# Another order of the spare uses and value products in the attention slots of a four-layer hybrid block

## The chip, the cores and the metric

The kernel runs on one core of one Trainium2 chip. The metric is the device time of one execution in microseconds. Before the change it was 2904.85 us, the median of three runs (2904.3 to 2906.27 us).

## The reference

The input x has 16 batches of 512 tokens with 128 features, in float32. Four layers follow each other, each added to x behind a layer norm: an attention with a relative position bias, a mixture of eight experts, an attention without bias, and the same mixture again.

```python
x = x + _L0_attn_a_ref(_layernorm(x), Wq, bq, Wk, bk, Wv, bv, Wo, bo, rel_bias)
x = x + _L0_ffn_ref(_layernorm(x), gate_w, w1, b1, w2, b2)
x = x + _L0_attn_b_ref(_layernorm(x), Wqkv, bqkv, Wout, bout)
x = x + _L0_ffn_ref(_layernorm(x), gate_w, w1, b1, w2, b2)
```

An attention has 16 heads of 8 features. For every batch and head it computes the scores of 512 queries against 512 keys, adds the bias (first attention only), takes the softmax over the keys and multiplies by the values; the heads together are multiplied by the output matrix.

```python
scores = jnp.einsum('bhqd,bhkd->bhqk', q * scale, k)
scores = scores + position_bias * 8.0          # first attention
attn = jax.nn.softmax(scores, axis=-1)
ctx_out = jnp.einsum('bhqk,bhkd->bhqd', attn, v)
return ctx_out @ Wo + bo
```

## The kernel before

The four layers run one behind the other: the first attention (its tensors begin with aa_), an expert phase (f_), the second attention (ab_), an expert phase. Both attentions are built by the same function, `attention_phase`; the change is in it and in the tables that it reads.

**Steps and stages.** The attention is a pipeline over the 16 batches. In step s four stages run together, on four batches: "front" for batch s + 2 (norm, transposition, q and k), "A" for batch s + 1 (the row maxima of the scores, and v), "B" for batch s (scores, exponentials, value products) and "tail" for batch s - 1 (end of the heads, output product, sum). Steps run from -2 to 16; steps -2, -1, 0 and 13 to 16 are written out, 1 to 12 run in a loop of two. At the ends some stages are off: step 0 has no tail, step 14 no front, step 15 no front and no A.

**Slots.** Each step has 16 slots, one for a head of stage B. Every engine runs through the slots in its own program, and semaphores tie them. In a slot TensorE makes:

- four score products (L580), one for each tile of 128 keys, c = 0 to 3. They alternate between the two banks of b_ps; product n waits until the exponential of product n - 2 has read its bank (`exp_done`, L579).
- the strip products of stage A (L564): four in four row groups of the array, for one tile of four heads, into the four banks of a_ps. The first and the third wait for VectorE's maxima of the slot before (`max_taken`, L562).
- the value products (L550) of four heads with one tile of keys, over exponentials of an earlier quad of slots; they add up in o_ps.
- in some slots one spare use (L588 to L590): transpositions or projections that all write the one bank `spare`. Each waits until the reader of the use before it has released the bank (`spare_free`, L481).

ScalarE makes four exponentials in a slot (L659) and, at places (slot, c) of the table SCALAR_SIDE behind the exponential of tile c, the side work: reads of the spare bank and the splitting of q and k in bfloat16 terms. At the start of slots 4 and 12 it copies o_ps (`keep_heads`, L645). VectorE takes the row maxima in two halves (L817) and behind both of them does what VECTOR_SIDE has for this slot: the negated maxima (L755, max_lo and max_hi), the end of the heads (L769, L774), the sum with x and its statistics (y.0 to y.2). GpSimd normalizes, splits the maxima (`split_max`), makes the rests of q and k, and in the first attention multiplies the exponentials by a band table (L739, L741), head by head; the value products there wait for the bands (L540). SyncE stores and loads q, k and the maxima through DRAM, in one queue.

The order within a slot of TensorE before: score product 0, strips, score product 1, spare use, score product 2, value products (in slots 0, 4, 8 and 12 behind product 3), score product 3.

Of the kernel before, what the change touches and what calls it, by code (L numbers as in the profile page):

```python
# [14 lines left out]
TILES = SEQ // P  # L15
HEADS, HEAD_DIM = 16, 8
GROUPS, GROUP = 4, 4
# [145 lines left out]
class Norm:  # L163
# [40 lines left out]
SLOTS = HEADS  # L204

SPARE_USES = [
    (0, "max_hi", "B"), (2, "xT", "front"), (3, "q", "front"), (5, "k", "front"), (6, "heads1", "tail"),
    (8, "max_lo", "A"), (9, "v", "A"), (10, "outT", "tail"), (12, "y", "tail"), (14, "heads0", "B"),
]


SCALAR_SIDE = [
    (2, 1, "xT", "front"), (3, 1, "q", "front"), (3, 2, "q_high", "front"), (4, 1, "q_mid", "front"),
    (5, 1, "k", "front"), (5, 2, "k_high", "front"), (6, 1, "k_mid", "front"), (9, 1, "v", "A"),
    (10, 1, "outT", "tail"),
]
VECTOR_SIDE = [
    (0, "max_hi", "B"), (6, "heads1", "tail"), (8, "max_lo", "A"), (12, "y.0", "tail"), (13, "y.1", "tail"),
    (14, "heads0", "B"), (15, "y.2", "tail"),
]  # L220

REST_SLOTS = {3: 0, 5: 1}
LAST_PART_SLOTS = {4: 0, 6: 1}


def active(stage, s):
# [19 lines left out]
def attention_phase(nc, sems, tag, x_sb, mv_all, rstd, ident, w_dram, rel_bias):  # L246
# [4 lines left out]
    with ExitStack() as ctx:  # L251
# [150 lines left out]
        with nc.Block() as block:  # L402
# [75 lines left out]
            def _(pe):  # L478
# [90 lines left out]
                def step(st, par, on):  # L569
                    for slot in range(SLOTS):  # L570
                        if on("A") and slot == 0:
                            pe.wait_ge(strip_loaded, st.at(lambda s: 16 * per_strip * (s + 2)))
                        if on("B") and slot % half == 0:
                            pe.wait_ge(stack_loaded[slot // half], st.at(lambda s: 16 * per_half * (s + 1)))
                            pe.wait_ge(max_stored[slot // half], st.at(lambda s: 16 * PARTS * (s + 1)))
                        for c in range(TILES):
                            if on("B"):

                                wait(pe, exp_done, st.at(lambda s: HEADS * TILES * s + TILES * slot + c - 1))  # L579
                                nc.tensor.matmul(b_ps[:, c % 2, :],  # L580
                                                 k_stack[0:B_ROWS, slot, c * P:(c + 1) * P],
                                                 q_stack[0:B_ROWS, slot, :],
                                                 start=True, stop=True).then_inc(b_full, 1)

                            if c == 0 and on("A"):
                                maxima_scores(st, par, slot)
                            if c == 1:
                                for at, what, stage in SPARE_USES:  # L588
                                    if at == slot and on(stage):
                                        spare_use(st, what, par)  # L590
                            if c == (TILES - 1 if slot % GROUP == 0 else 2):
                                value_products(st, par, on, slot)

                steps(pe, step)

            @block.scalar
# [71 lines left out]
            def _(pool):  # L668
# [49 lines left out]
                def step(st, par, on):  # L718
                    for slot in range(SLOTS):
                        if on("front") and slot == 0:  # L720
                            normalize(st)
                        if on("front") and slot == 10:
                            add_bias(st)
                        if on("B") and slot == 1:
                            split_max(st, 1)
                        if on("A") and slot == 9:
                            split_max(st, 0)
                        if on("front") and slot in REST_SLOTS:
                            rests(st, REST_SLOTS[slot])
                        if on("front") and slot in LAST_PART_SLOTS:  # L730
                            last_part(st, LAST_PART_SLOTS[slot])
                        if biased and on("B"):
                            pool.wait_ge(exp_done, st.at(lambda s: TILES * (HEADS * s + slot + 1)))
                            flat = probs[:, slot % (2 * GROUP), :, :].rearrange("p c q -> p (c q)")
                            diagonal = SEQ + P
                            first = flat[:, 0:(TILES - 1) * diagonal].rearrange("p (c q) -> p c q", q=diagonal)
                            first = first[:, :, 0:BAND]
                            table = band[:, slot:slot + 1, :].broadcast_to([P, TILES - 1, BAND])
                            nc.gpsimd.tensor_tensor(first, first, table, ALU.mult)  # L739
                            final = flat[:, (TILES - 1) * diagonal:(TILES - 1) * diagonal + P]  # L740
                            nc.gpsimd.tensor_tensor(final, final, band[:, slot, 0:P],  # L741
                                                    ALU.mult).then_inc(band_done, 1)
# [901 lines left out]
```

## Time and profile before

| | before |
|---|---|
| median of three runs | 2904.85 us |
| the profiled execution | 2904.85 us, span 2903.0 us |
| TensorE products busy | 2326.5 us (80%) |
| VectorE busy | 1769.6 us (61%) |
| ScalarE busy | 1739.7 us (60%) |
| GpSimd busy | 1315.2 us (45%) |
| exponentials of the second attention | 574.6 us, 160.3 us idle ahead of them |
| exponentials of the first attention | 574.6 us, 203.6 us idle ahead of them |

Busy times are sums over the whole span, in which the two attentions take about 850 and 810 us, so a share says little on one stage. The idle time ahead of a group is read with its releaser: it names the instruction whose end set the waiting one free.

### The profile page before, as it was taken

The page shows a single profiled execution, that of the slowest core. Times are in us where ns is not written, and L with a number is a line of the kernel's source. Part 1 is how long each engine was busy: PE and PEld are TensorE (multiplying, and loading weights), DVE is VectorE, ACT ScalarE, POOL GpSimd, SP SyncE. Part 2 cuts the span into 40 slices and gives each one's busy share as a digit, 9 for nine tenths or more (in the row PEclk, how much of TensorE's full clock was granted, in tenths as well). Part 3 has the DMA queues.
Part 4 walks back from the last instruction along what each step waited for, and adds up shares of the span by engine and source line. Part 5 has one row for each costly group of instructions (what it writes and reads, how often), then busy time and mean ns, then how long its engine had stood idle before and what let it go on. Part 6 is the DMA issues. An engine that isn't in the chain of part 4 may idle for free. (4 is left out here: it accounts for less than half of the span.)

```text
span 2903.0 us, 56217 instructions
## 1 busy us (share of the span) xinstructions
PE 2326.5 (80%) x14892; PEld 1142.6 (39%) x14893; DVE 1769.6 (61%) x3240; ACT 1739.7 (60%) x3947; POOL 1315.2 (45%) x1535
## 2 busy tenths in 40 slices
PE   1389998999999865999724999999999987498983
PEld 0122222222222255888721222222222226488873
DVE  4477787787778263223465788788888845322234
ACT  0167777777777613566411787878788772255641
POOL 1257777777776537470652121212222101747156
PEclk9999999999999957999965899999999996699997
DMA  7443543543544022232324344453545412223234
GB/s 196 110 93 79 129 101 81 131 94 86 127 93 94 17 84 89 84 113 59 93 52 118 80 123 108 95 128 86 133 93 131 100 34 76 79 90 108 68 86 120
DMA packets 335248, 280.43 MB, mean 97 GB/s; under 512 B 47288, under 2 KB 318488, under 8 KB 335128
## 3 DMA queue, kind: packets, MB, share of 16 engines
q1 hardware_dynamic: 318760, 245.60, 33.9%
q0 software_dynamic: 16384, 33.59, 3.7%
q8 instruction: 47, 0.77, 0.1%
q14 instruction: 57, 0.47, 0.1%
HBM read 153.20 MB, written 123.95 MB: 95 GB/s over the span
## 5 line engine op out<-in xcount | busy, mean ns | idle before, releaser
L817 DVE TENSOR_REDUCE aa_row_max<-aa_a_ps 128x2 f32<-128x1024 f32 x512 | 601.8, 1219 | 201.4 <-PE aa_a_ps L564 193.7
L817 DVE TENSOR_REDUCE ab_row_max<-ab_a_ps 128x2 f32<-128x1024 f32 x512 | 601.8, 1219 | 167.8 <-PE ab_a_ps L564 163.2
L659 ACT ACTIVATE aa_probs<-aa_b_ps 128x512 f32<-128x512 f32 x1024 | 574.6, 599 | 203.6 <-PE aa_b_ps L580 198.3
L659 ACT ACTIVATE ab_probs<-ab_b_ps 128x512 f32<-128x512 f32 x1024 | 574.6, 599 | 160.3 <-PE ab_b_ps L580 153.9
L1365 ACT ACTIVATE f_hiddenT<-f_up_ps,f_small_cols 128x128 f32<-128x128 f32 x1192 | 340.0, 368 | 228.3 <-PE f_down_ps L1320 214.1
L739 POOL TENSOR_TENSOR aa_probs<-aa_probs,aa_band 128x576 f32<-128x576 f32 x256 | 359.6, 1405 | 182.6 <-ACT aa_probs L659 182.6
L580 PE MATMUL aa_b_ps<-aa_q_stack,aa_k_stack 99*128 99x512 bf16 x1024 | 368.7, 395 | 53.5 <-ACT aa_probs L659 31.9
L580 PE MATMUL ab_b_ps<-ab_q_stack,ab_k_stack 99*128 99x512 bf16 x1024 | 366.5, 392 | 54.7 <-ACT ab_probs L659 32.1
L1240 POOL DMA_INDIRECT f_row_space<-results_dram,f_slot_of x256 | 243.9, 953 | 306.3 <-DMA results_dram<-f_ys 229.8
L1311 PE MATMUL f_up_ps<-f_xsT,f_w_now 128*128 128x128 f32 x2384 | 341.4, 288 | 25.0 <-DVE f_w_now L1511 22.3
L1311 PEld LDWEIGHTS f_up_ps<-f_xsT,f_w_now 128*128 128x128 f32 x2384 | 303.2, 199 | 43.1 <-issue 26.0
L1320 PE MATMUL f_down_ps<-f_w,f_hiddenT 128*128 x2384 | 316.1, 276 | 3.5 <-ACT f_hiddenT L1365 3.5
L1222 POOL DMA_INDIRECT sorted_dram<-f_row_space,f_slot_of x256 | 248.8, 972 | 147.5 <-issue 77.4
L550 PE MATMUL aa_o_ps<-aa_probs,aa_v_pairs 128*18 128x512 f32 x2048 | 274.8, 610 | 25.9 <-POOL aa_probs L741 24.4
L1320 PEld LDWEIGHTS f_down_ps<-f_w,f_hiddenT 128*128 128x128 f32 x2384 | 291.4, 193 | 4.7 <-issue 4.7
L1517 DVE TENSOR_TENSOR f_ys<-f_down_ps,f_b_rows 128x128 f32<-128x128 f32 x298 | 86.3, 289 | 318.1 <-PE f_down_ps L1320 316.3
L550 PE MATMUL ab_o_ps<-ab_probs,ab_v_pairs 128*18 128x512 f32 x2048 | 270.0, 600 | 0.7 <-ACT ab_probs L659 0.7
L580 PEld LDWEIGHTS aa_b_ps<-aa_q_stack,aa_k_stack 99*128 99x128 bf16 x1024 | 89.8, 97 | 415.4 <-ACT aa_probs L659 320.7
L580 PEld LDWEIGHTS ab_b_ps<-ab_q_stack,ab_k_stack 99*128 99x128 bf16 x1024 | 89.9, 97 | 412.6 <-ACT ab_probs L659 326.9
L1511 DVE COPY f_w_now<-f_w 128x512 f32 x298 | 127.9, 431 | 197.5 <-issue 100.8
L695 POOL CAST ab_max_parts<-ab_max_negated 32x128 bf16<-32x128 f32 x32 | 8.9, 279 | 427.3 <-DVEq L759 381.2
L1358 ACT COPY f_xsT<-f_xT_ps 128x128 f32<-128x128 f32 x298 | 82.6, 277 | 158.9 <-PE f_xT_ps L1303 110.4
(245 smaller groups left out, 2300.6 us busy)
## 6 DMA issues: line engine op xcount, KB each, us to landing
f_xs<-sorted_dram SPq DMA_DIRECT2D x298, 64.0 KB
results_dram<-f_ys SPq DMA_DIRECT2D x298, 64.0 KB
aa_q_parts_dram<-aa_q_parts SPq DMA_DIRECT2D x48, 384.0 KB
aa_k_stack<-aa_k_parts_dram SPq DMA_DIRECT2D x96, 192.0 KB
aa_q_stack<-aa_q_parts_dram SPq DMA_DIRECT2D x96, 192.0 KB
ab_q_parts_dram<-ab_q_parts SPq DMA_DIRECT2D x48, 384.0 KB, 7.1
ab_k_stack<-ab_k_parts_dram SPq DMA_DIRECT2D x96, 192.0 KB
ab_q_stack<-ab_q_parts_dram SPq DMA_DIRECT2D x96, 192.0 KB
```

The lines of the kernel that those rows point to most:

```text
L550: last = nc.tensor.matmul(o_ps[32 * j:32 * j + PAIR_COLS, :], v_pairs[which][:, c, first:first + PAIR_COLS], probs[:, h % (2 * GROUP), c, ...
L580: nc.tensor.matmul(b_ps[:, c % 2, :], k_stack[0:B_ROWS, slot, c * P:(c + 1) * P], q_stack[0:B_ROWS, slot, :], start=True, stop=True).then_ ...
L659: nc.scalar.activation(probs[:, slot % (2 * GROUP), c, :], b_ps[:, c % 2, :], ACT.Exp).then_inc(exp_done, 1)
L739: nc.gpsimd.tensor_tensor(first, first, table, ALU.mult)
L817: nc.vector.reduce_max(by_head[:, GROUP * g + 2 * i:GROUP * g + 2 * i + 2, c], a_ps[:, 2 * i:2 * i + 2, :], AX.X).then_inc(max_taken, 1)
L1222: nc.gpsimd.indirect_dma_start(out=xs_dram[c % 2], in_=x_norm[:, CHUNK_START[c] + t, :], in_offset=None, out_offset=bass.IndirectOffsetOnA ...
L1240: nc.gpsimd.indirect_dma_start(out=result(c, i, t), out_offset=None, in_=ys_dram[c % 2], in_offset=bass.IndirectOffsetOnAxis(ap=slots(c, i ...
L1311: last = nc.tensor.matmul(up_ps[:, parity, span], w1_now[:, parity, span], xsT[:, parity, :], start=True, stop=True)
L1320: last = nc.tensor.matmul(down_ps[:, parity, 0:EMBD], hiddenT[:, parity, f * P:(f + 1) * P], w2_sb[:, bass.ds(e, 1), f, :].rearrange("p o ...
L1365: last = nc.scalar.activation(hiddenT[:, parity, span], up_ps[:, parity, span], ACT.Relu, bias=b1_cols[:, bass.ds(e, 1), f])
L1511: nc.vector.tensor_copy(w1_now[:, parity, :], w1_sb[:, bass.ds(e, 1), :].rearrange("p o n -> p (o n)")).then_inc(w1_ready, 1)
L1517: nc.vector.tensor_tensor(ys[:, buffer, :], down_ps[:, parity, 0:EMBD], b2_rows[:, bass.ds(e, 1), :].rearrange("p o n -> p (o n)"), ALU.ad ...
```

## The change

The table of the spare uses gives nine of ten uses another slot or place in the order, and TensorE makes a spare use at the end of its slot, no longer behind score product 1. The strips go from behind score product 0 to behind product 1, the value products from behind product 2 to behind product 1 (in slots 0, 4, 8 and 12 they stay behind product 3). The places where ScalarE, VectorE and GpSimd read what the spare uses make move with them.

```diff
 SPARE_USES = [
-    (0, "max_hi", "B"), (2, "xT", "front"), (3, "q", "front"), (5, "k", "front"), (6, "heads1", "tail"),
-    (8, "max_lo", "A"), (9, "v", "A"), (10, "outT", "tail"), (12, "y", "tail"), (14, "heads0", "B"),
+    (1, "xT", "front"), (2, "max_hi", "B"), (3, "q", "front"), (5, "k", "front"), (6, "heads1", "tail"),
+    (7, "v", "A"), (8, "outT", "tail"), (9, "max_lo", "A"), (10, "y", "tail"), (13, "heads0", "B"),
 ]
 SCALAR_SIDE = [
-    (2, 1, "xT", "front"), (3, 1, "q", "front"), (3, 2, "q_high", "front"), (4, 1, "q_mid", "front"),
-    (5, 1, "k", "front"), (5, 2, "k_high", "front"), (6, 1, "k_mid", "front"), (9, 1, "v", "A"),
-    (10, 1, "outT", "tail"),
+    (2, 0, "xT", "front"), (4, 0, "q", "front"), (4, 2, "q_high", "front"), (5, 2, "q_mid", "front"),
+    (6, 0, "k", "front"), (6, 2, "k_high", "front"), (8, 0, "k_mid", "front"), (8, 2, "v", "A"),
+    (9, 0, "outT", "tail"),
 ]
 VECTOR_SIDE = [
-    (0, "max_hi", "B"), (6, "heads1", "tail"), (8, "max_lo", "A"), (12, "y.0", "tail"), (13, "y.1", "tail"),
-    (14, "heads0", "B"), (15, "y.2", "tail"),
+    (3, "max_hi", "B"), (7, "heads1", "tail"), (10, "max_lo", "A"), (11, "y.0", "tail"), (12, "y.1", "tail"),
+    (13, "y.2", "tail"), (14, "heads0", "B"),
 ]
-REST_SLOTS = {3: 0, 5: 1}
-LAST_PART_SLOTS = {4: 0, 6: 1}
+REST_SLOTS = {5: 0, 7: 1}
+LAST_PART_SLOTS = {6: 0, 9: 1}
...
-                            if c == 0 and on("A"):
+                            if c == 1 and on("A"):
                                 maxima_scores(st, par, slot)
-                            if c == 1:
-                                for at, what, stage in SPARE_USES:
-                                    if at == slot and on(stage):
-                                        spare_use(st, what, par)
-                            if c == (TILES - 1 if slot % GROUP == 0 else 2):
+                            if c == (TILES - 1 if slot % GROUP == 0 else 1):
                                 value_products(st, par, on, slot)
+                        for at, what, stage in SPARE_USES:
+                            if at == slot and on(stage):
+                                spare_use(st, what, par)
...
-                        if on("B") and slot == 1:
+                        if on("B") and slot == 3:
                             split_max(st, 1)
-                        if on("A") and slot == 9:
+                        if on("A") and slot == 11:
                             split_max(st, 0)
```

TensorE's program in slot 3 of step 13 of the first attention, before (aa_b_ps are score products, aa_a_ps strips, aa_o_ps value products, the aa_spare row is the projection q; the first score product is the last of slot 2 together with product 0 of slot 3):

```order
L580 MATMUL aa_b_ps<-aa_q_stack,aa_k_stack 128x512 [waits aa_exp_done] x2
L564 MATMUL aa_a_ps<-aa_k_strip,aa_q_strip 128x512 [waits aa_max_taken]
L564 MATMUL aa_a_ps<-aa_k_strip,aa_q_strip 128x512
L564 MATMUL aa_a_ps<-aa_k_strip,aa_q_strip 128x512 [waits aa_max_taken]
L564 MATMUL aa_a_ps<-aa_k_strip,aa_q_strip 128x512
L580 MATMUL aa_b_ps<-aa_q_stack,aa_k_stack 128x512 [waits aa_exp_done]
L512 MATMUL aa_spare<-aa_x_normT,aa_w 128x512 [waits aa_spare_free]
L580 MATMUL aa_b_ps<-aa_q_stack,aa_k_stack 128x512 [waits aa_exp_done]
L550 MATMUL aa_o_ps<-aa_probs,aa_v_pairs 18x512 x4
```

The same slot after the change, from max_hi (L498), the spare use that now ends slot 2, to the first score products of slot 4:

```order
L498 MATMUL aa_spare<-ident,aa_row_max 32x128 [waits aa_spare_free,aa_max_taken]
L580 MATMUL aa_b_ps<-aa_q_stack,aa_k_stack 128x512 [waits aa_exp_done] x2
L564 MATMUL aa_a_ps<-aa_k_strip,aa_q_strip 128x512 [waits aa_max_taken]
L564 MATMUL aa_a_ps<-aa_k_strip,aa_q_strip 128x512
L564 MATMUL aa_a_ps<-aa_k_strip,aa_q_strip 128x512 [waits aa_max_taken]
L564 MATMUL aa_a_ps<-aa_k_strip,aa_q_strip 128x512
L550 MATMUL aa_o_ps<-aa_probs,aa_v_pairs 18x512 x4
L580 MATMUL aa_b_ps<-aa_q_stack,aa_k_stack 128x512 [waits aa_exp_done] x2
L512 MATMUL aa_spare<-aa_x_normT,aa_w 128x512 [waits aa_spare_free]
L580 MATMUL aa_b_ps<-aa_q_stack,aa_k_stack 128x512 [waits aa_exp_done] x2
```

Score products now stand in pairs, strips and value products directly behind each other, and the projection stands between the last pair of its slot and the first of the next.

VectorE's program before, from the statistics of y in slot 15 to the negated maxima max_hi (L755) in slot 0 of the next step:

```order
L795 BN_AGGR aa_mv<-aa_stats 128x2 [waits aa_stats_ready]
L795 BN_AGGR aa_mv<-aa_stats 128x2 x3
L798 COPY mv_all<-aa_mv 128x8 [waits aa_mv_ready]
L817 TENSOR_REDUCE aa_row_max<-aa_a_ps 128x2 [waits aa_a_full,aa_mv_kept]
L817 TENSOR_REDUCE aa_row_max<-aa_a_ps 128x2 [waits aa_a_full]
L755 TENSOR_SCALAR aa_max_negated<-aa_spare 32x128 [waits aa_spare_full,aa_max_chain]
```

After the change (line numbers one lower), from the end of the heads in slot 14 to the maxima of slot 4:

```order
L773 TENSOR_TENSOR aa_heads_out<-aa_spare,aa_recip 128x4x32
L816 TENSOR_REDUCE aa_row_max<-aa_a_ps 128x2 [waits aa_a_full] x2
L816 TENSOR_REDUCE aa_row_max<-aa_a_ps 128x2 [waits aa_a_full,aa_mv_kept]
L816 TENSOR_REDUCE aa_row_max<-aa_a_ps 128x2 [waits aa_a_full] x7
L754 TENSOR_SCALAR aa_max_negated<-aa_spare 32x128 [waits aa_spare_full,aa_max_chain]
L816 TENSOR_REDUCE aa_row_max<-aa_a_ps 128x2 [waits aa_spare_free,aa_a_full]
```

The negated maxima now stand behind the eight maxima of slots 0 to 3, so behind both of slot 3, the slot at whose end TensorE asks for the spare bank again.

## Rows read from the trace of the kernel before

**Rows 1.** Costliest groups: busy us, mean ns of one, idle before and releaser.
```profile
L659 ACT ACTIVATE ab_probs<-ab_b_ps 128x512 f32<-128x512 f32 x1024 | 574.6, 599 | 160.3 <-PE ab_b_ps L580 153.9
```

**Rows 2.** Copies of v by tile, thirteen steps: duration min/median/max, first, last start.
```profile
L619 ACT COPY ab_v_pairs<-ab_spare x13: 653/662/664, 1682.6 to 2286.7; 128x512 f32<-128x512 f32 x13
L619 ACT COPY aa_v_pairs<-aa_spare x13: 653/653/662, 242.1 to 888.1; 128x512 f32<-128x512 f32 x13
```

**Rows 3.** Busy us by engine, clock, DMA share, GB/s; thirteen ab steps.
```profile
1653.00:2306.00 653.00, 614.24 (x3817) 183.38 (x3818) 533.92 (x645) 528.56 (x974) 136.94 (x193) 1.00 0.46 111
```

**Rows 4.** Timeline, ab, slots 6 to 8: start us, us, engine, line, [idle <-releaser].
```profile
2076.22 0.62 ACT L608 ACTIVATE ab_k_parts<-ab_rest 128x512 bf16<-128x512 f32 x1
2076.74 0.59 ACT L659 ACTIVATE ab_probs<-ab_b_ps 128x512 f32<-128x512 f32 x1
2077.26 0.61 PE L580 MATMUL ab_b_ps<-ab_q_stack,ab_k_stack 99*128 99x512 bf16 x2
2077.40 0.35 DVE L769 RECIPROCAL ab_recip<-ab_spare 128x32 f32<-128x32 f32 x1
2077.69 1.08 ACT L659 ACTIVATE ab_probs<-ab_b_ps 128x512 f32<-128x512 f32 x2 [0.36 <-PE ab_b_ps L580]
2077.78 0.49 DVE L774 TENSOR_TENSOR ab_heads_out<-ab_spare,ab_recip 128x128 f32<-128x128 f32 x2
2077.80 0.40 PE L564 MATMUL ab_a_ps<-ab_k_strip,ab_q_strip 24*128 24x512 bf16 x4
2078.23 2.36 DVE L817 TENSOR_REDUCE ab_row_max<-ab_a_ps 128x2 f32<-128x1024 f32 x2
2078.34 0.88 PE L580 MATMUL ab_b_ps<-ab_q_stack,ab_k_stack 99*128 99x512 bf16 x2
2079.15 1.05 PE L550 MATMUL ab_o_ps<-ab_probs,ab_v_pairs 128*18 128x512 f32 x8
2080.14 0.60 PE L580 MATMUL ab_b_ps<-ab_q_stack,ab_k_stack 99*128 99x512 bf16 x2
2080.56 1.08 ACT L659 ACTIVATE ab_probs<-ab_b_ps 128x512 f32<-128x512 f32 x2 [0.71 <-PE ab_b_ps L580]
2080.67 0.40 PE L564 MATMUL ab_a_ps<-ab_k_strip,ab_q_strip 24*128 24x512 bf16 x4
```

**Rows 5.** Timeline of TensorE in aa, strips and the score product behind.
```profile
603.33 0.39 PE L564 MATMUL aa_a_ps<-aa_k_strip,aa_q_strip 28*128 28x512 bf16 x4
603.66 0.39 PE L580 MATMUL aa_b_ps<-aa_q_stack,aa_k_stack 99*128 99x512 bf16 x1
```

**Rows 6.** Timeline in ab: projection q in slot 3, negated maxima in slot 8.
```profile
2064.92 0.34 PEld L512 LDWEIGHTS ab_spare<-ab_x_normT,ab_w 128*128 128x128 f32 x2
2065.07 1.02 PE L512 MATMUL ab_spare<-ab_x_normT,ab_w 128*128 128x512 f32 x2
2065.93 0.38 PE L580 MATMUL ab_b_ps<-ab_q_stack,ab_k_stack 99*128 99x512 bf16 x1
...
2083.38 0.27 DVE L755 TENSOR_SCALAR ab_max_negated<-ab_spare 32x128 f32<-32x128 f32 x1
```

**Rows 7.** Groups of GpSimd in aa, columns as in rows 1.
```profile
L739 POOL TENSOR_TENSOR aa_probs<-aa_probs,aa_band 128x576 f32<-128x576 f32 x256 | 359.6, 1405 | 182.6 <-ACT aa_probs L659 182.6
L741 POOL TENSOR_TENSOR aa_probs<-aa_probs,aa_band 128x128 f32<-128x128 f32 x256 | 116.6, 455 | 0.0
L710 POOL TENSOR_TENSOR aa_rest<-aa_proj,aa_k_parts 128x512 f32<-128x512 f32 x16 | 18.5, 1158 | 43.9 <-ACT aa_k_parts L603 43.9
```

**Rows 8.** The copy of mv_all by line, columns as in rows 2.
```profile
L798 DVE COPY mv_all<-aa_mv x16: 172/1140/1275, 262.9 to 1022.3; 128x8 f32 x12, 128x8 f32<-128x8 f32 x4
L798 DVE COPY mv_all<-ab_mv x16: 170/172/173, 1703.2 to 2414.5; 128x8 f32 x12, 128x8 f32<-128x8 f32 x4
```

**Rows 9.** Two stretches in slots 3 to 6 of aa, columns as in rows 3.
```profile
652.00:655.00 3.00, 1.39 (x7) 0.28 (x3) 2.36 (x2) 3.00 (x7) 3.00 (x4) 0.96 0.00 0
655.00:662.00 7.00, 6.88 (x25) 1.34 (x25) 2.36 (x2) 3.11 (x6) 2.77 (x3) 0.53 0.00 0
```

## What was predicted, before the result was known

> **What bounds the kernel now.** I read first where ScalarE's exponentials wait, then the length of a step, then one slot instruction by instruction. The group of exponentials in the second attention (ab) has 574.6 us of work and 160.3 us of idle time ahead of it, 153.9 us of that ended by TensorE's score products [rows 1]: ScalarE waits for TensorE, and TensorE in turn stands until an exponential has emptied one of the two banks. A step (one batch) is the distance of two copies of v: (2286.7 - 1682.6)/12 = 50.34 us in ab and (888.1 - 242.1)/12 = 53.83 us in the first attention, aa [rows 2]. In 653 us of ab no engine is full: TensorE 614, VectorE 534, ScalarE 529 us, at a granted clock of 1.00 [rows 3]. So a step is a chain of waits between the three, and its price is read slot by slot. The change leaves the two expert phases alone.
>
> I name a slot's score products B0 to B3, the four strip products A, the four value products PV. In a slot of ab without a spare use [rows 4], B3 and the next slot's B0 start as a pair at 2077.26 (0.61 us for two against 0.39 for one, so 0.22 to 0.23 apart), A at 2077.80 (0.54 behind the first of the pair, 0.31 behind B0), B1 at 2078.34, B2 0.49 later (0.88 for the two), PV at 2079.15 (0.32 behind B2), the next pair at 2080.14. PV to the next B is 0.99 us; a B gives its exponential 0.43 us after its start; exponentials follow 0.49 us apart and last 0.59; B1 starts 0.05 after the end of the one at 2077.69. ScalarE stands 0.71 us once in the slot, behind PV. The slot takes 2080.14 - 2077.26 = 2.88 us. VectorE starts its two maxima 0.43 us after A and needs 2.36 us.
>
> **The change part by part.** No arithmetic is added or removed; three TensorE groups move, and with them the reads by ScalarE, VectorE and GpSimd.
>
> *A goes behind B1, PV directly behind A.* Before, A had a gap of its own between B0 and B1; now A and PV stand in one gap. With time 0 at B1's start: A 0.31; the next B after an A follows 0.33 later (603.33 to 603.66 [rows 5]), and I take the same for PV: 0.64; B2 0.64 + 0.99 = 1.63; B3 1.85; their exponentials start at 2.06 and 2.55, the last ends at 3.14; the next B1, which needs that bank, starts at 3.20. A plain slot costs 3.20 instead of 2.88. The distance from A to PV is in no row: it can lie between 0 (PV beside A) and 0.42 (0.33 and the 0.1 us by which other groups follow a B later than a B does); I take the nearest row, 0.33.
> In the Trainium skill, "TensorE: Matmul & The Clock Gate", section "Part 3: Packing small matmuls — row/col tiling", a weight load overlaps running products only where its row groups are others. PV loads all 128 rows, so by that rule 0 would not be reached and the slot would stay near 3.20. The trace agrees so far as 0.31 (B to A) and 0.33 (A to B) stand against 0.22 (B to B).
>
> *Slots 0, 4, 8, 12 keep PV behind B3.* B0 is there at -0.22, its exponential ends at 0.80 if the slot before ended on a PV or a spare use, else at 0.53; without sides B2 0.64, B3 1.08, PV 1.40, next B0 2.39, next B1 2.61: slot 0 costs 2.61. In slot 12 ScalarE copies o_ps first (counted as a side, 0.52, part of it in its stand): 3.04. Slot 1 pays 0.27 back: VectorE finishes slot 0's maxima at 0.31 + 0.43 + 2.36 = 3.10, and slot 1's third strip waits for it until 3.19 instead of 2.92: 3.47.
>
> *Spare uses at the end of the slot.* Behind B3 (1.85) a use starts at 2.08. xT, max_hi, heads1, max_lo, heads0 are over before the next B0 can go (2.71), and cost nothing; ScalarE's stand and TensorE's own wait cover them. Three uses find the bank still taken, because its reader on VectorE comes behind both maxima of the same slot:
> - slot 3: max_hi is read at 3.10 and takes 0.27 [rows 6]; q then starts 0.08 (2080.59 to 2080.67, A after a maximum [rows 4]) and 0.15 (its weights, 2064.92 to 2065.07 [rows 6]) later, about 3.62; the next B follows 0.86 behind q (2065.93), B1 0.22 later: 4.70.
> - slot 7: heads1's reads take 2077.40 to 2078.27, 0.87 [rows 4]; v starts at 4.22, and with 0.89 (q's 0.86 and its slightly longer products) and 0.22 the slot costs 5.33.
> - slot 10: y behind max_lo, 3.62 + 0.89 + 0.22 = 4.73.
> Everything behind the waiting product stands with it: B0 and B1 of the next slot, so ScalarE, so the next A and VectorE. In the old order each reader had a slot to itself.
>
> *ScalarE's sides.* Behind an exponential a side costs 0.52 (2076.22 to 2076.74). Behind exponential 0 it lies in the gap of A and PV and is free. Behind exponential 2 it delays number 3 and so the next B1: slots 5 and 6 cost 3.20 + 0.52 = 3.72. In slot 4 q's read holds exponential 1 until about 1.3; it ends at 1.9, B3 follows at 1.95, PV 0.32 later at 2.27, the next B0 at 3.25, B1 at 3.48. In slot 8 k_mid does the same with 0.52: B3 1.87, PV 2.19, outT 3.18; its four transposes, half of q's 0.86 by an estimate, put the next B0 at 3.62 and B1 at 3.85.
>
> Step of ab: 2.61 + 3.47 + 3.20 + 4.70 + 3.48 + 3.72 + 3.72 + 5.33 + 3.85 + 3.20 + 4.73 + 3.20 + 3.04 + 3 x 3.20 = 57.9 us.
>
> *In aa GpSimd comes in.* A band costs 1.405 + 0.455 = 1.86 us [rows 7]. Slot 15's last exponential ends at 3.14, its band at 5.05, that is 1.85 in slot 0, where quad 3's PV would start at 1.40: 0.45. Slot 4's last exponential ends at 3.40, its band at 5.3, q's rest (1.16 [rows 7]) at 6.46, that is 2.98 in slot 5, where q_mid would start at 2.55: 0.48 with the semaphore. The copy of mv_all (L798), now in slot 13, takes 1.14 us against 0.17 in ab [rows 8]; of the 0.97 more some 0.2 fit beside 2 x 2.36 us of maxima in two slots of 3.20, and 0.78 make the strips of slot 15 late. Sum 59.6 us.
> By "SBUF — State Buffer", section "Who interferes with whom", in the Trainium skill, VectorE's copy and GpSimd lock each other out for a whole instruction. By that rule L798 can cost 0.17 where GpSimd is idle and up to 1.5 us behind a fresh band, 0 to 1.2 us in this term; 1.14 of the row lies within, and I keep it.
>
> *The clock.* Where TensorE was busy 1.39 us in a stretch of 3, the granted clock fell to 0.53 in the next 7 us [rows 9], the lower of its two levels for most of that. aa's 53.83 us hold such stretches, ab's none. The three new stands are 1.6 to 2.1 us long. I count one low stretch per step: 3.4 us long it costs at most half of that, 1.7 us; I take 1.3, since TensorE isn't the bound all the time (an estimate; bounds 0 and three times 1.7).
>
> Sum: ab 57.9 + 1.3 - 50.34 = +8.9, aa 59.6 + 1.3 - 53.83 = +7.1, together 16.0 in each of the 13 steps that run all stages, 208 us. Step 0 has no tail (no stand in slots 7 and 10, -3.7): +8.6 over both attentions. Step 14 has no front: without q's stand (1.5) and the sides of slots 4, 5, 6 and 8 (0.4 + 0.5 + 0.5 + 0.8) it is some 3.7 shorter than a full one; counted as step 0: +8.6. Step 15 has no A, its plain slots 2.88 and the leading ones 2.61, about -1.5 each, -3. Start of each attention: max_lo is two slots later in a step that only runs A, +2 each at most. 208 + 8.6 + 8.6 - 3 = +222 us. The profiled execution took 2904.85 us, 2903.0 of it span, and is the median run itself: 2904.85 + 222 = about 3126 us.
>
> **The rivals.**
> - *PV runs beside A* (gap 0 instead of 0.33). For it: the four A run at once. Against: the exposed 0.1 us at each change of shape. Nine plain slots get 0.32 back, 2.9 a step over 28 steps: 3126 - 81 = 3045 us. 12%.
> - *The spare bank is free in time*: VectorE gets its side work done before the product asks. For it: VectorE is busy in only 534 of 653 us [rows 3]. Against: its read stands behind both maxima in program order. Without the three stands, 1.5 + 2.13 + 1.53 = 5.2 a step, and without the low clock 1.3, over 28 steps: -182, 2944 us. 7%.
> - *The clock falls at every stand*: 2.6 more a step, +73: 3200 us. 16%.
> - *Faster: pairs of full banks take ScalarE through the gap*, so that the 0.71 us stand goes and a plain slot falls to 2.88 - 0.71 = 2.17. For it: two exponentials wait at each gap, where only one waited behind PV. Against: the gap is 1.63 + 0.43 long and two exponentials are 1.08. It decides from 2.35 a slot down (9 x 0.85 = 7.6 makes up for the stands in ab). At 2.17 nine slots give 9.3 a step: ab 48.6, aa 50.3, -5.3 over 13 steps: about 2835 us. 2%.
>
> **How the numbers follow.** Forecast 62% at 3126, own range 3085 to 3165 (0.1 us more or less in A to PV, 0 to 2 low stretches). The rest as given, and 1% that all cancels. What can be told from no change is 0.2%, 6 us: faster 0.02, same 0.01, slower 0.97. The range 3030 to 3205 leaves out the second and the last rival and the outer halves of the others.
>
> **What would show it.** In the profile after: v copies 57 to 62 us apart; q, v and y products (L512 in slot 3, L508, L527) with waits that end at VectorE's max_negated or heads_out, about 1.5, 2.1 and 1.5 us; PV 0.3 us behind A; exponentials waiting for score products some 1.0 us in a plain slot; a granted clock under 1.00 in ab. The prediction is wrong if those products start without VectorE's release, if the plain slot stays at 2.9, or if the clock is low over whole steps.

## The result, and the profile after

The changed kernel takes 3097.91 us, the median of four runs (3097.76 to 3098.3), against 2905.56 us for the kernel before on the same chip (four runs, 2904.3 to 2907.3). The ratio is 1.0662, with an interval from 1.0643 to 1.068: slower by 192 us. The profiled execution took 3099.42 us, 3097.6 of them its span, so 194.6 more than the profiled execution before; the forecast was 222 more.

From the profile's page, the costliest groups (busy us, mean ns of one, idle time ahead and its releaser); the second row answers to [rows 1]:

```profile
L658 ACT ACTIVATE aa_probs<-aa_b_ps 128x512 f32<-128x512 f32 x1024 | 566.4, 598 | 319.7 <-PE aa_b_ps L580 317.2
L658 ACT ACTIVATE ab_probs<-ab_b_ps 128x512 f32<-128x512 f32 x1024 | 566.4, 598 | 305.7 <-PE ab_b_ps L580 303.2
```

The exponentials cost what they did; ScalarE's idle time ahead of them in ab nearly doubled, from 160.3 to 305.7 us, and TensorE's score products still end it. The copies of v by tile (durations, first and last start) and one window over twelve steps of ab (us, busy time of TensorE's products, its weight loads, VectorE, ScalarE, GpSimd, then granted clock, DMA share, GB/s) answer to [rows 2, 3]:

```profile
L618 ACT COPY ab_v_pairs<-ab_spare x13: 648/668/673, 1767.0 to 2464.6; 128x512 f32<-128x512 f32 x13
...
L618 ACT COPY aa_v_pairs<-aa_spare x13: 664/668/672, 246.6 to 953.7; 128x512 f32<-128x512 f32 x13
...
1767.00:2464.00 697.00, 581.21 (x3528) 166.31 (x3527) 495.05 (x601) 478.81 (x900) 127.67 (x181) 0.98 0.40 96
```

A step is now (2464.6 - 1767.0)/12 = 58.13 us in ab, where it was 50.34, and (953.7 - 246.6)/12 = 58.93 us in aa, where it was 53.83. Over 13 steps that makes 101 + 66 us of the 195; the remaining 28 lie in the steps at the ends. No engine got more work: TensorE makes 294 products in a step of ab, before and after. The busy share of TensorE's products in the window fell from 94% to 83%.

Two things make the steps longer. The first is in every plain slot, one that neither a spare use nor side work lengthens. TensorE and ScalarE in ab, slots 14 and 15 (start, duration, engine, line, [idle time and releaser]); it answers to [rows 4]:

```profile
2019.45 0.39 PE L564 MATMUL ab_a_ps<-ab_k_strip,ab_q_strip 24*128 24x512 bf16 x4
...
2019.78 1.05 PE L550 MATMUL ab_o_ps<-ab_probs,ab_v_pairs 128*18 128x512 f32 x8
...
2020.77 0.60 PE L580 MATMUL ab_b_ps<-ab_q_stack,ab_k_stack 99*128 99x512 bf16 x2
2021.19 2.17 ACT L658 ACTIVATE ab_probs<-ab_b_ps 128x512 f32<-128x512 f32 x4 [1.03 <-PE ab_b_ps L580]
...
2022.65 0.39 PE L564 MATMUL ab_a_ps<-ab_k_strip,ab_q_strip 24*128 24x512 bf16 x4
```

Strips to strips is 3.20 us, where it was 2.87. ScalarE runs four exponentials in one piece (2.17 us) and then stands 1.03 us: the 0.71 of before, plus 0.32 for the strips, which now stand ahead of the value products in the same gap.

The second is a stand of TensorE at the spare bank. The idle time by the line of the projections q, v and y and by its releaser (us, times); the prediction asked for these rows:

```profile
  DVE ab_max_negated L754: 39.4, 28
...
  DVE ab_heads_out L773: 54.8, 28
...
  DVE ab_max_negated L754: 38.0, 28
```

The three lines are those of q, v and y in ab; aa has the same figures. They count 28 times because the weight load and the product each stood in 14 steps, and come to 1.4, 2.0 and 1.4 us on average, where the prediction said about 1.5, 2.1 and 1.5. Slot 3 shows one such stand:

```profile
1978.31 2.36 DVE L816 TENSOR_REDUCE ab_row_max<-ab_a_ps 128x2 f32<-128x1024 f32 x2 [0.84 <-PE ab_a_ps L564]
1979.19 0.60 PE L580 MATMUL ab_b_ps<-ab_q_stack,ab_k_stack 99*128 99x512 bf16 x2
1979.62 1.09 ACT L658 ACTIVATE ab_probs<-ab_b_ps 128x512 f32<-128x512 f32 x2 [1.03 <-PE ab_b_ps L580]
1980.58 0.27 DVE L754 TENSOR_SCALAR ab_max_negated<-ab_spare 32x128 f32<-32x128 f32 x1
1980.91 1.13 PE L512 MATMUL ab_spare<-ab_x_normT,ab_w 128*128 128x512 f32 x2 [1.11 <-DVE ab_max_negated L754]
...
1981.87 0.60 PE L580 MATMUL ab_b_ps<-ab_q_stack,ab_k_stack 99*128 99x512 bf16 x2
1982.29 0.60 ACT L658 ACTIVATE ab_probs<-ab_b_ps 128x512 f32<-128x512 f32 x1 [1.11 <-PE ab_b_ps L580]
```

VectorE takes both maxima first, then the negated maxima that empty the bank; only then, 0.06 us after their end, does q start, and the next slot's score products behind it. ScalarE stood 1.03 us ahead of this slot's second pair already and stands 1.11 us again here: two stands in a slot, where a plain slot has one.

### The profile page after: what moved, and what is told of

It is laid out like the page before. It is cut to its first block and busy times, and to the rows that moved or that the text cites. A ratio compares the mean times of both kernels' runs of the same rounds, so it can differ in the third digit from the quotient of the medians.

```text
span 3097.6 us, 56217 instructions
## 1 busy us (share of the span) xinstructions
PE 2346.9 (76%) x14892; PEld 1128.6 (36%) x14893; DVE 1774.6 (57%) x3240; ACT 1715.7 (55%) x3947; POOL 1317.2 (43%) x1535
## 5 line engine op out<-in xcount | busy, mean ns | idle before, releaser
L658 ACT ACTIVATE aa_probs<-aa_b_ps 128x512 f32<-128x512 f32 x1024 | 566.4, 598 | 319.7 <-PE aa_b_ps L580 317.2
L658 ACT ACTIVATE ab_probs<-ab_b_ps 128x512 f32<-128x512 f32 x1024 | 566.4, 598 | 305.7 <-PE ab_b_ps L580 303.2
L738 POOL TENSOR_TENSOR aa_probs<-aa_probs,aa_band 128x576 f32<-128x576 f32 x256 | 359.3, 1404 | 293.4 <-ACT aa_probs L658 293.4
L580 PE MATMUL ab_b_ps<-ab_q_stack,ab_k_stack 99*128 99x512 bf16 x1024 | 358.6, 399 | 92.8 <-ACT ab_probs L658 74.4
L580 PE MATMUL aa_b_ps<-aa_q_stack,aa_k_stack 99*128 99x512 bf16 x1024 | 355.9, 396 | 95.4 <-ACT aa_probs L658 76.7
L550 PE MATMUL ab_o_ps<-ab_probs,ab_v_pairs 128*18 128x512 f32 x2048 | 278.8, 618 | 1.0 <-ACT ab_probs L658 1.0
L580 PEld LDWEIGHTS ab_b_ps<-ab_q_stack,ab_k_stack 99*128 99x128 bf16 x1024 | 83.5, 98 | 456.5 <-ACT ab_probs L658 436.3
L580 PEld LDWEIGHTS aa_b_ps<-aa_q_stack,aa_k_stack 99*128 99x128 bf16 x1024 | 81.7, 97 | 457.8 <-ACT aa_probs L658 433.6
```

Of the source, the lines that this page charges most:

```text
L550: last = nc.tensor.matmul(o_ps[32 * j:32 * j + PAIR_COLS, :], v_pairs[which][:, c, first:first + PAIR_COLS], probs[:, h % (2 * GROUP), c, ...
L580: nc.tensor.matmul(b_ps[:, c % 2, :], k_stack[0:B_ROWS, slot, c * P:(c + 1) * P], q_stack[0:B_ROWS, slot, :], start=True, stop=True).then_ ...
L658: nc.scalar.activation(probs[:, slot % (2 * GROUP), c, :], b_ps[:, c % 2, :], ACT.Exp).then_inc(exp_done, 1)
```

## The experiments

Theory at the start: the stands at the spare bank carry most of the loss and the strips in the gap of the value products most of the rest. Rival: the readers on VectorE aren't what is late, or the strips cost nothing there. All ratios are to the kernel before, on the same chip.

**The readers ahead of the maxima.** VectorE does its side work at the start of the slot, all else as changed:

```diff
                     for slot in range(SLOTS):
+                        for at, what, stage in VECTOR_SIDE:
+                            if at == slot and on(stage):
+                                side(st, what)
                         for i in range(2):
...
-                        for at, what, stage in VECTOR_SIDE:
-                            if at == slot and on(stage):
-                                side(st, what)
```

> The changed kernel with one edit: VectorE does the side work of a slot ahead of that slot's maxima, so max_hi, heads1 and max_lo are read before TensorE asks for the spare bank again. Theory (three stands of TensorE at the spare bank): slots 3, 7 and 10 fall from 4.8, 5.5 and 4.8 us to about 3.4 each, 4.7 us a step over 28 steps, and the low stretches of the clock that follow slot 7 go too (some 11 of 2.4 us): 3098 - 130 - 26 = about 2942 us, still slower than before the change, since the plain slot stays at 3.20. Rival (the stands only show where VectorE is late anyway, so that the side work ahead of the maxima makes the strips late instead): under 40 us gained, 3060 us or more.

It took 2956.8 us, ratio 1.0172 (1.0148 to 1.0197): 141 us of the 192 are gone. The idle list of q's line holds no VectorE any more, nor do those of v and y, and the copies of v stand (2335.1 - 1643.1)/13 = 53.2 and (892.5 - 184.3)/13 = 54.5 us apart:

```profile
  ACT aa_proj L625: 3.1, 2
  ACT ab_proj L625: 3.1, 2
...
L618 ACT COPY aa_v_pairs<-aa_spare x14: 664/670/670, 184.3 to 892.5; 128x512 f32<-128x512 f32 x14
...
L618 ACT COPY ab_v_pairs<-ab_spare x14: 664/666/667, 1643.1 to 2335.1; 128x512 f32<-128x512 f32 x14
```

The stands theory holds. It missed 2942 by 15 us; beside that stands that the stretches of low granted clock (counted here and below from step 1 of each attention on) fell from ten to four in ab but rose from seven to twelve in aa, although the stands were gone there too. A step of ab with one is 1.5 us longer than one without (54.2 against 52.7). That the 15 us are theirs is likely and not shown.

**The strips back behind product 0.** One character of the changed kernel:

```diff
-                            if c == 1 and on("A"):
+                            if c == 0 and on("A"):
                                 maxima_scores(st, par, slot)
```

> The changed kernel with one edit: the strips go back behind score product 0, the value products stay behind product 1. Theory (strips and value products in one gap cost the plain slot 0.32 us): plain slots fall from 3.20 to 2.88, in nine slots of a step; slots behind a spare use give some 0.3 back, since the strips then stand behind the use and ahead of product 1: about -1.7 us a step, 3098 - 48 = about 3050 us. Rival (PV ran beside the strips, and the plain slot is 3.20 for another reason, such as the pairs): no change of the plain slot, 3090 to 3105 us.

It took 3039.88 us, ratio 1.0442 (1.0404 to 1.0479), 58 us less than the changed kernel; the trace is of a run of 3048.11. A plain slot, ab, slots 14 and 15:

```profile
2051.00 0.39 PE L580 MATMUL ab_b_ps<-ab_q_stack,ab_k_stack 99*128 99x512 bf16 x1
2051.32 0.40 PE L564 MATMUL ab_a_ps<-ab_k_strip,ab_q_strip 24*128 24x512 bf16 x4
...
2051.65 0.39 PE L580 MATMUL ab_b_ps<-ab_q_stack,ab_k_stack 99*128 99x512 bf16 x1
...
2051.97 1.05 PE L550 MATMUL ab_o_ps<-ab_probs,ab_v_pairs 128*18 128x512 f32 x8
2052.96 0.61 PE L580 MATMUL ab_b_ps<-ab_q_stack,ab_k_stack 99*128 99x512 bf16 x2
2053.39 2.33 ACT L658 ACTIVATE ab_probs<-ab_b_ps 128x512 f32<-128x512 f32 x4 [0.71 <-PE ab_b_ps L580]
...
2054.36 0.40 PE L564 MATMUL ab_a_ps<-ab_k_strip,ab_q_strip 24*128 24x512 bf16 x4
```

The 1.03 us stand is 0.71 again: the strips' price in the gap is confirmed. But the slot is 3.04, not 2.88. Product 1 follows product 0 by 0.65 us (2051.00 to 2051.65), its exponential would follow by 0.49, so ScalarE loses 0.16 inside the row of four (2.33 instead of 2.17). Before the change product 3 and the next product 0 stood as a pair ahead of the strips, and an exponential covered them.

So the plain slots, 0.16 us each, make little of the 58 us. A step of ab without a low stretch fell from 57.2 to 54.9 us, and 2.0 of these 2.3 lie in slots 3, 7 and 10 (from first exponential to first exponential 4.79, 5.53 and 4.82 us, now 4.30, 4.53 and 4.33): strips that go earlier let the maxima and the readers behind them start earlier, and the waits of q, v and y for VectorE fell from 39.4, 54.8 and 38.0 to 28.9, 36.6 and 29.0. In aa the low stretches rose from seven to nineteen; between the profiled executions it gained 7 us, ab 44.

**Both**, the two edits together:

> The changed kernel with both edits of the first two runs: readers ahead of the maxima and strips behind score product 0. What is left of the change is the spare uses at the slot's end, value products one product earlier and the new places of the side work. Theory (the stands and the shared gap are all that made it slower): step of the second attention 50 to 51.5 us against 50.3 before, of the first some 52: 2860 to 2925 us. Rival (the new places of ScalarE's sides or the spare uses at the end cost by themselves): 2960 us or more.

It took 2947.83 us, ratio 1.0128 (1.0097 to 1.0159), only 9 us below the readers alone, and missed both expectations.

```profile
L618 ACT COPY aa_v_pairs<-aa_spare x14: 662/662/670, 185.7 to 893.6; 128x512 f32<-128x512 f32 x14
...
L618 ACT COPY ab_v_pairs<-ab_spare x14: 664/667/667, 1645.1 to 2320.2; 128x512 f32<-128x512 f32 x14
...
186.00:893.00 707.00, 632.20 (x3809) 180.79 (x3801) 540.32 (x640) 531.19 (x973) 510.84 (x611) 0.96 0.43 102
```

In ab the step fell by 1.3 us against the readers alone, to 51.9; in aa it stayed at 54.5, since the low stretches there rose from 12 (44 us) to 24 (82 us), with the granted clock at 0.96 over the window. Every full step of aa holds at least one of them. All 18 in full steps begin in slots 0 and 12, which take 3.2 to 3.4 us without one and 4.0 to 4.4 with one.

The second half of the theory at the start, that the strips make most of the rest, is thus shown only in part: 0.16 of their 0.32 us came back in a plain slot, and 42 us over the kernel before are left. In ab slots 4, 6, 7 and 8 take 3.48, 3.39, 3.23 and 3.87 us where they took 2.90, 3.06, 2.87 and 2.97, and slots 3 and 9 give 1.1 of these 2.2 back.

**The strips last in the slot**, with the readers first:

```diff
-                            if c == 1 and on("A"):
+                            if c == TILES - 1 and on("A"):
                                 maxima_scores(st, par, slot)
```

> The changed kernel with readers ahead of the maxima, and the strips behind score product 3 instead of product 1. In the run with strips behind product 0 the plain slot was 3.03 us and not the 2.88 worked out. Theory (there the strips stood between products 0 and 1, so product 1 came 0.31 + 0.33 behind a product 0 that ScalarE lets go at 2.39: 3.03; behind product 3 they fill a gap in which TensorE waits for ScalarE): plain slots 2.88; slot 7 keeps a stand of some 0.6 us, since heads1 is then read behind the late maxima of slot 6; step of the second attention some 51 us, 2925 to 2945 us. Rival (pairs of score products make a slot of 3.0 us wherever the strips stand): plain slots 3.0 or more.

It took 2945.89 us, ratio 1.0137 (1.012 to 1.0154), 0.9 us above the expected range. The plain slots fell to between 2.6 and 2.96 us, where they were 3.20. Slots 3, 7, 8 and 10, with q, v, outT and y, paid it back, at 3.7 to 4.2 for 3.45 to 3.87 in ab, and slot 0 too, at 3.61 for 2.87, and with eight low stretches for four a step of ab stayed at 53.2 us, where some 51 were expected. v waits for VectorE again, though less (0.35 us in place of 1.96 on average in ab), since the maxima that stand ahead of its reader now start later:

```profile
  DVE ab_heads_out L773: 9.9, 28
```

**ScalarE's sides in the gap**, with the readers first:

```diff
-    (2, 0, "xT", "front"), (4, 0, "q", "front"), (4, 2, "q_high", "front"), (5, 2, "q_mid", "front"),
-    (6, 0, "k", "front"), (6, 2, "k_high", "front"), (8, 0, "k_mid", "front"), (8, 2, "v", "A"),
+    (2, 0, "xT", "front"), (4, 0, "q", "front"), (4, 1, "q_high", "front"), (6, 0, "q_mid", "front"),
+    (6, 0, "k", "front"), (7, 0, "k_high", "front"), (8, 0, "k_mid", "front"), (8, 1, "v", "A"),
```

> The changed kernel with readers ahead of the maxima, and the sides that stood behind exponential 2 moved into the gap of strips and value products: q_high and v behind exponential 1 of slots 4 and 8, q_mid and k behind exponential 0 of slot 6, k_high behind exponential 0 of slot 7. Theory (a side behind exponential 2 delays exponential 3 and so the next product 1 by 0.52, one in the gap is free): slots 5 and 6 fall from 3.3 and 3.7 us by 1.0 together, 2957 - 29 = about 2928 us. Rival (ScalarE's sides cost their time wherever they stand): 2950 to 2960 us.

It took 2940.29 us, ratio 1.0114 (1.0097 to 1.0131), between the two. Slots 5 and 6 fell in the sum from 7.06 to 6.46 in ab and from 7.47 to 6.46 in aa, so sides behind exponential 2 did cost; the low stretches rose in ab from four to seven and gave part of it back.

Here I asked another question: what in the kernel before is still late. In aa its step is 3.5 us longer than in ab, with GpSimd on the path.

**GpSimd's rests later, y one slot earlier**, in the kernel before:

```diff
-    (8, "max_lo", "A"), (9, "v", "A"), (10, "outT", "tail"), (12, "y", "tail"), (14, "heads0", "B"),
+    (8, "max_lo", "A"), (9, "v", "A"), (10, "outT", "tail"), (11, "y", "tail"), (14, "heads0", "B"),
...
-    (2, 1, "xT", "front"), (3, 1, "q", "front"), (3, 2, "q_high", "front"), (4, 1, "q_mid", "front"),
-    (5, 1, "k", "front"), (5, 2, "k_high", "front"), (6, 1, "k_mid", "front"), (9, 1, "v", "A"),
+    (2, 1, "xT", "front"), (3, 1, "q", "front"), (3, 2, "q_high", "front"), (5, 0, "q_mid", "front"),
+    (5, 1, "k", "front"), (5, 2, "k_high", "front"), (8, 1, "k_mid", "front"), (9, 1, "v", "A"),
...
-REST_SLOTS = {3: 0, 5: 1}
-LAST_PART_SLOTS = {4: 0, 6: 1}
+REST_SLOTS = {4: 0, 7: 1}
+LAST_PART_SLOTS = {6: 0, 9: 1}
```

VECTOR_SIDE has y.0 to y.2 in slots 11 to 13 to go with it.

> The kernel before with some side work later: q's rest in GpSimd's slot 4, q_mid behind exponential 0 of slot 5, k's rest in slot 7, k_mid in slot 8, last parts in slots 6 and 9; y one slot earlier with its sums in slots 11 to 13. TensorE's order within a slot stays. In the first attention of the kernel before, slots 3 to 5 cost 3.6 us a step more than the same slots of the second, and slots 0 and 1 about 1 us. Theory (q's rest stands ahead of slot 3's band in GpSimd's queue, so value products of slot 4 and q_mid wait for it, and the copy of mv_all waits for a band): steps of the first attention fall from 53.8 to about 51 us, those of the second stay at 50.3: 2905 - 36 = about 2868 us. Rival (the extra time of the first attention is the bands themselves): within 10 us of 2905.

It took 2903.46 us, ratio 0.9992 (0.9978 to 1.0005): no change, a miss by 35 us. Slot by slot the gain is there and is given back (slots of aa from first exponential to first exponential, median of twelve steps, us):

| slot | 1 | 4 | 5 | 11 | 15 |
|---|---|---|---|---|---|
| before | 3.45 | 3.98 | 4.31 | 3.34 | 2.87 |
| rests later, y earlier | 2.88 | 3.13 | 3.57 | 3.96 | 3.63 |
| rests later, y unmoved, maximum for the copy (next experiment) | 2.88 | 3.13 | 3.57 | 3.34 | 2.87 |

With y there slot 11 takes 0.62 longer, in ab as well, where nothing was to be won: between the profiled executions aa gained 6.2 us from its first exponential to its last and ab lost 5.9. The copy of mv_all still waits for GpSimd; it now hurts slot 15 in place of slot 1:

```profile
L798 DVE COPY mv_all<-aa_mv x16: 172/1291/1294, 256.4 to 1017.6; 128x8 f32 x12, 128x8 f32<-128x8 f32 x4
```

**The rests later, y unmoved, and the copy as a maximum over one element**, in the kernel before:

```diff
-                        nc.vector.tensor_copy(tokens(mv_all, st.at(lambda s: TILES * (s - 1))),
-                                              mv[:]).then_inc(mv_kept, 1)
+                        nc.vector.reduce_max(tokens(mv_all, st.at(lambda s: TILES * (s - 1))),
+                                             mv[:].rearrange("p t (c o) -> p t c o", o=1), AX.X).then_inc(mv_kept, 1)
```

> The kernel before with q's rest in GpSimd's slot 4, q_mid behind exponential 0 of slot 5, k's rest in slot 7, k_mid in slot 8, the last parts in slots 6 and 9, y where it was, and the copy of mv_all made by VectorE as a maximum over one element, so that it isn't a copy any more. Theory: slots 4 and 5 of the first attention fall by 1.5 us a step as in the run with the later GpSimd work, y in slot 12 gives back the 0.6 us that it cost in slot 11, and the 0.7 us a step of slots 0 and 1 go if the copy waited for GpSimd's band: 2905 - 13 x 2.2 to 2.6 = 2870 to 2880 us, faster than both kernels. Rival (the copy waits for something else and the maximum over one element waits as long): slots 0 and 1 stay at 3.5 and 3.6 us, about 2885 us.

It took 2872.93 us, ratio 0.9888 (0.9872 to 0.9905): faster than both kernels, by 1.1% than the one before. The copy by line, the copies of v in aa, and a window over thirteen steps of aa:

```profile
L798 DVE TENSOR_REDUCE mv_all<-aa_mv x16: 160/162/164, 262.7 to 992.9; 128x8 f32 x12, 128x8 f32<-128x8 f32 x4
...
L619 ACT COPY aa_v_pairs<-aa_spare x14: 653/653/653, 190.7 to 858.5; 128x512 f32<-128x512 f32 x14
...
191.00:858.00 667.00, 615.69 (x3807) 180.67 (x3800) 532.61 (x640) 527.10 (x974) 509.50 (x610) 1.00 0.45 108
```

The write takes 162 ns where the copy took 1140 [rows 8], and a step of aa 51.4 us where it took 53.83: 13 times 2.46 is 32 of the 33 us. Not all of it is the waits themselves. Of the full steps of aa before, those without a low stretch took 52.6 us on average and the seven with one 54.1 to 56.0; here they take 51.3 to 51.6 and none has one. So some 1.2 us a step are the waits, and 1.1 are the clock that no longer falls; all seven stretches began in slot 4. Slot 4 shows what moving the rests does. The kernel before:

```profile
490.23 1.15 POOL L710 TENSOR_TENSOR aa_rest<-aa_proj,aa_q_parts 128x512 f32<-128x512 f32 x1 [1.21 <-ACT aa_q_parts L603]
...
491.34 1.41 POOL L739 TENSOR_TENSOR aa_probs<-aa_probs,aa_band 128x576 f32<-128x576 f32 x1
...
493.29 1.05 PE L550 MATMUL aa_o_ps<-aa_probs,aa_v_pairs 128*18 128x512 f32 x8 [0.75 <-POOL aa_probs L741]
...
494.91 0.60 ACT L659 ACTIVATE aa_probs<-aa_b_ps 128x512 f32<-128x512 f32 x1 [1.32 <-PE aa_b_ps L580]
```

and with the rests later:

```profile
480.90 1.40 POOL L739 TENSOR_TENSOR aa_probs<-aa_probs,aa_band 128x576 f32<-128x576 f32 x1 [1.70 <-ACT aa_probs L659]
...
482.67 1.16 POOL L710 TENSOR_TENSOR aa_rest<-aa_proj,aa_q_parts 128x512 f32<-128x512 f32 x1
482.84 1.05 PE L550 MATMUL aa_o_ps<-aa_probs,aa_v_pairs 128*18 128x512 f32 x8
...
484.25 0.60 ACT L659 ACTIVATE aa_probs<-aa_b_ps 128x512 f32<-128x512 f32 x1 [0.89 <-PE aa_b_ps L580]
```

Before, the rest stood ahead of the last band of a quad, whose value products then waited 0.75 us for GpSimd; now the band goes first, and the value products wait no more.

## Why the prediction came out as it did, point by point

- *A plain slot at 3.20.* Measured 3.20. Strips to value products is 0.33 (2019.45 to 2019.78), the row that was taken [rows 5]; with that the rival of value products beside the strips falls. The Trainium skill's rule on weight loads ("TensorE: Matmul & The Clock Gate", "Part 3: Packing small matmuls — row/col tiling") agrees with the 0.33. The strips put back (2.88 expected, 3.04 measured) show what hid them before, the pair of score products ahead of them, which neither the prediction nor that expectation says.
- *The step of ab, slot by slot.* From product 1 to the next product 1 (medians of twelve steps) thirteen of the sixteen slots lie within 0.04 us of their terms; the three stands are the others.
- *The three stands.* They are at the places and by the releasers named; 141 us went when the readers moved. The size missed by 0.17 us each. Slot 3 took 4.53 from its product 1 to the next, slot 7 5.16, slot 10 4.56, for 4.70, 5.33 and 4.73. Two terms made it: VectorE's reader starts 2.27 us behind the start of its maxima (1978.31 to 1980.58), where 2.36 was counted, and from its end to the next score products it is 1.02 us (1980.85 to 1981.87), where 0.23 + 0.86 = 1.09 was counted.
- *The clock.* This term missed in both its parts: one low stretch of 3.4 us in each step, at 1.3 us. In the granted clock's record the 13 full steps of ab hold six, five of 6.8 us and one of 3.4, and those of aa three of 6.8 (the others lie in the steps at the ends). The stretch in [rows 9] is one of 6.8 us already, 7 us at 0.53; the other six of aa before last 3.4. The steps of ab are 57.2 us long without and 59.5 with one of 6.8, from first exponential to first exponential: such a stretch costs 2.3. As a mean that came to 1.0 a step in ab and 0.6 in aa.
- *The extra of aa.* 0.45 + 0.48 + 0.78 = 1.7 was counted; the shortest full steps of aa and ab differ by 58.3 - 57.2 = 1.1, and its parts are partly others (medians, from first exponential to first exponential). Slot 0 is 0.49 longer than in ab, as counted, but slot 1 gives 0.24 back. The copy of mv_all did take long (median 1022 ns below), but slot 15 of aa is only some 0.25 us longer than in ab, in place of 0.78. q's rest, counted at 0.48 in slot 5, cost 0.02 there. What the term left out is GpSimd's split of max_hi, which the change moved to slot 3: in GpSimd's program it stands ahead of that slot's band, the value products of slot 4 wait for the band (0.40 us at 466.34), and slot 4 is 0.42 longer. Slot 12 is 0.18 longer.

```profile
L797 DVE COPY mv_all<-aa_mv x16: 173/1022/1125, 266.1 to 1104.1; 128x8 f32 x12, 128x8 f32<-128x8 f32 x4
```

- *The ends.* Counted 8.6 + 8.6 - 3 = 14, measured 25 from first exponential to first exponential (the 28 above go by the copies of v): step 0 +4.9 over both attentions, step 14 +18.5, step 15 +1.8. Step 14 was taken as 3.7 shorter than a full step and set against a full step of before. But before, step 14 is short as well, 48.7 us for 50.3 in ab and 50.1 for 53.7 in aa, and that is 5.2 of the 9.9 that are missing. In aa step 14 now takes 60.6 us, longer than a full step, with three low stretches and slot 4 at 5.4. There q's stand is gone, GpSimd's band of slot 3 still starts only behind the split of max_hi (L701), and the value products of slot 4 stand 1.99 us for it:

```profile
993.59 0.41 POOL L701 TENSOR_TENSOR aa_max_parts<-aa_max_rest,aa_max_parts 32x128 bf16<-32x128 f32 x1
993.97 1.39 POOL L738 TENSOR_TENSOR aa_probs<-aa_probs,aa_band 128x576 f32<-128x576 f32 x1
...
995.83 1.22 PE L550 MATMUL aa_o_ps<-aa_probs,aa_v_pairs 128*18 128x512 f32 x8 [1.99 <-POOL aa_probs L740]
```

- *The sum.* The 13 full steps came to 170 where 208 stood, the ends to 25 where 14 stood: 195 for 222. Of the 38 too much, the three stands and the clock make 13 each, the extra of aa 8. The two causes that carry the loss in ab were right; the clock, the extra of aa and step 14 were not, and that 38 too much and 11 too little leave only 27 is in part luck.
- *The rivals.* A bank free in time (2944) was made by hand in the first experiment and gave 2956.8. A clock that falls at every stand (3200) did not come: most stands left it at 1.00. Pairs of full banks that take ScalarE through the gap (2835) did not come either: its stand grew from 0.71 to 1.03.

## What to carry to other kernels

When several products share one bank, ask what the reader's engine does ahead of the read, in its own program order, before a product is put where it needs the bank: here a read of 0.27 us behind 2.3 us of maxima held up TensorE, ScalarE and VectorE itself. The same holds for GpSimd, where the split of max_hi stood ahead of a band. Two jobs that each hide alone in a gap add up when put in the same one. Beside a busy GpSimd a short VectorE copy on the path can be worth writing as an operation that doesn't wait for it.

## What the runs showed of the hardware

The copy of 128x8 numbers took 0.17 us in ab, and in aa 1.14 before, 1.02 after and 1.29 with the rests later and y earlier (medians); as a maximum over an axis of one element it took 0.16 in both attentions, though GpSimd was busy 509.5 of 667 us in aa. A copy in the kernel before and a maximum in the fastest, 0.28 and 0.29 us into a band of GpSimd:

```profile
638.42 1.40 POOL L739 TENSOR_TENSOR aa_probs<-aa_probs,aa_band 128x576 f32<-128x576 f32 x1 [1.06 <-ACT aa_probs L659]
638.70 1.14 DVE L798 COPY mv_all<-aa_mv 128x8 f32 x1 [0.24 <-DVE aa_mv L795]
...
622.03 1.40 POOL L739 TENSOR_TENSOR aa_probs<-aa_probs,aa_band 128x576 f32<-128x576 f32 x1 [1.06 <-ACT aa_probs L659]
622.32 0.16 DVE L798 TENSOR_REDUCE mv_all<-aa_mv 128x8 f32 x1 [0.24 <-DVE aa_mv L795]
```

The copy ends 0.02 to 0.03 us behind the band, and so does, in all eight kernels with the copy, every copy that starts while the larger part of a band (L739, L738 after the change) runs. The others took 0.17, also where a band started 0.01 us behind the copy (890.71 in the run with the rests later and y earlier), and with the strips last and the readers first no copy met a band. By "SBUF — State Buffer", section "Who interferes with whom", in the Trainium skill, a reduction on this chip never takes the ports that VectorE shares with GpSimd and a copy can; these rows agree.

The same stand led to a low clock in one step and to none in another. Two stands of v in ab after the change, each with the stretch ahead and the stretch behind (columns as in the window at the start):

```profile
1993.00:1997.00 4.00, 2.29 (x16) 0.49 (x16) 3.11 (x5) 2.07 (x4) 0.65 (x1) 1.00 0.16 41
1998.00:2004.00 6.00, 5.24 (x37) 1.52 (x36) 3.62 (x4) 4.69 (x9) 2.39 (x2) 1.00 1.07 213
2050.00:2054.00 4.00, 2.24 (x15) 0.44 (x15) 3.04 (x5) 2.28 (x5) 0.86 (x1) 1.00 0.09 21
2055.00:2061.00 6.00, 5.82 (x24) 1.86 (x23) 2.36 (x2) 3.14 (x6) 2.38 (x2) 0.50 1.07 208
```

TensorE was busy 2.29 and 2.24 of 4 us; after the first stand the clock stayed at 1.00, after the second it went to 0.50, the lower level, and TensorE made 24 products in 6 us instead of 37. Nor does taking the stands away end the low stretches in aa (7 with the stands, 12 without, 24 with the strips moved as well). What tips the clock in one step and not in the next stays open; the fastest kernel had one such stretch in aa, where the kernel before had seven.
